# Token norms that sum channel tiles in pairs on other engines, and feed-forward products by token halves

**Profiler page.** How to read it: one execution, slowest core, us unless ns; L and a number is a source line. 1 busy time by engine, 2 the same in 40 slices (tenths; PEclk the granted TensorE clock), 3 DMA queues, 4 the chain that set the end, 5 groups by cost and what they waited for, 6 DMA issues and landing times. The chain is left out here.

```text
span 6379.0 us, 51312 instructions
## 1 busy us (share of the span) xinstructions
PE 5589.8 (88%) x17632; PEld 2508.9 (39%) x17632; DVE 4374.9 (69%) x5690; ACT 2516.8 (39%) x3268; POOL 3076.5 (48%) x1460
## 2 busy tenths in 40 slices
PE   6879988799888998789987899878998789987899
PEld 3343443434434344343433434334343344433434
DVE  3985649866497665966559675596656967479574
ACT  2533335333353333534335333453334534244332
POOL 1863518534285442844438353383534825258352
PEclk9999999999999999999999999999999999999999
DMA  3420024100241002410024100240003400034001
GB/s 130 145 77 0 1 87 145 70 1 21 77 144 60 0 27 82 144 50 0 27 90 145 40 1 27 100 148 27 1 27 110 152 14 1 27 123 142 10 1 40
DMA packets 101754, 401.01 MB, mean 63 GB/s; under 512 B 11464, under 2 KB 12512, under 8 KB 96864
## 3 DMA queue, kind: packets, MB, share of 16 engines
q1 hardware_dynamic: 101440, 397.20, 17.5%
HBM read 379.16 MB, written 17.99 MB: 62 GB/s over the span
## 5 line engine op out<-in xcount | busy, mean ns | idle before, releaser
L1608 POOL TENSOR_TENSOR arena<-arena 128x1024 f32<-128x1024 f32 x512 | 1206.0, 2360 | 1538.6 <-DVE arena L1337 1379.0
L1636 POOL TENSOR_TENSOR arena<-arena 128x1024 f32<-128x1024 f32 x448 | 1079.7, 2410 | 1483.4 <-ACT arena L1264 1430.6
L1337 DVE TENSOR_TENSOR_SCAN arena<-arena,ps 128x512 f32<-128x512 f32 x1024 | 1268.6, 1239 | 0.2
L692 PE MATMUL ps<-arena,ident 128*128 128x512 f32 x2048 | 988.5, 602 | 18.3 <-POOL arena L1608 18.3
L1077 ACT ACTIVATE arena<-arena,vecs 128x1024 f32<-128x1024 f32 x512 | 587.3, 1147 | 639.6 <-DVE arena L1337 636.5
L1264 ACT ACTIVATE arena<-ps 128x1024 f32<-128x1024 f32 x512 | 519.7, 1025 | 665.7 <-PE ps L877 647.7
L1480 DVE TENSOR_REDUCE maxima<-ps 128x1 f32<-128x1024 f32 x512 | 607.6, 1221 | 241.9 <-PE ps L854 237.3
L1317 DVE TENSOR_TENSOR ps<-arena,ps 128x512 f32<-128x512 f32 x1024 | 689.4, 674 | 33.3 <-PE ps L667 29.3
L667 PE MATMUL ps<-scans,sel 96*128 96x512 bf16 x1024 | 377.6, 399 | 364.9 <-DVE arena L1337 338.8
L875 PE MATMUL ps<-qk_parts 128*128 128x512 f32 x2048 | 621.1, 425 | 24.8 <-DVE arena L1493 14.8
L887 PE MATMUL ps<-arena 128*64 128x512 f32 x2048 | 522.3, 611 | 0.0
(11 more groups left out here) (162 smaller groups left out, 7363.1 us busy)
## 6 DMA issues: line engine op xcount, KB each, us to landing
arena<-c_rows SPq DMA_DIRECT2D x552, 512.0 KB, 3.6
arena<-in_x SPq DMA_DIRECT2D x34, 1024.0 KB, 8.8
arena<-in_fc SPq DMA_DIRECT2D x8, 2048.0 KB, 13.4
out<-arena SPq DMA_DIRECT2D x32, 512.0 KB, 2.8
arena<-in_proj SPq DMA_DIRECT2D x9, 1024.0 KB, 4.8
scans<-in_c SPq DMA_DIRECT2D x8, 1024.0 KB, 5.5
arena<-in_c SPq DMA_DIRECT2D x8, 1024.0 KB, 8.6
arena<-in_fc SPq DMA_DIRECT2D x1, 4096.0 KB
```

The source lines that it names most:

```text
L692: mm = pe.matmul(out, ident[:], HC[:, u % 3, BANK * k:BANK * k + BANK], start=False, stop=n == N_STATE - 1)
L1337: ins = nc.vector.tensor_tensor_scan(h[:, cs][:, w], DECAY[:, u % 2, cs][:, w], ring(t)[:, w], start, ALU.mult, ALU.add)
L1608: ins = nc.gpsimd.tensor_tensor(HC[:, u % 3, :], H[:, u % 3, :], CB[:, j % 3, :], ALU.mult)
L1636: nc.gpsimd.tensor_tensor(sums, PR[:, 0, :] if kt == 1 else sums, PR[:, i % 4, :], ALU.add).then_inc(den_pool.sem, 1)
```

**Timings so far.**

| what | before |
|---|---|
| device time, median of 3 runs | 6375.31 us (6374.62 to 6388.23) |
| the profiled execution's own time | 6380.64 us |
| its span in the trace | 6379.0 us |
| TensorE (PE) busy with matmuls | 5589.8 us, 88% of the span |
| VectorE (DVE) busy | 4374.9 us, 69% |
| GpSimd (POOL) busy | 3076.5 us, 48% |
| ScalarE (ACT) busy | 2516.8 us, 39% |
| mean granted TensorE clock | 0.969 of full speed |

**Reference program.**

```python
def _ln_t(v, eps=1e-5):
    m = jnp.mean(v, axis=-1, keepdims=True)
    s = jnp.var(v, axis=-1, keepdims=True)
    return (v - m) / jnp.sqrt(s + eps)

def _L1_ffn_ref(x, fc1_w, fc1_b, fc2_w, fc2_b):
    b, f, c = x.shape
    ll, lh, hl, hh = _haar_dwt2(x)          # ll = half the sum of a 2 x 2 block (tokens x channels)
    ll_up = _interp_linear_last(ll, c)
    h = jax.nn.gelu(jnp.einsum('bfc,hc->bfh', ll_up, fc1_w) + fc1_b, approximate=False)
    ll_new = jnp.einsum('bfh,oh->bfo', h, fc2_w) + fc2_b
    return _haar_idwt2(ll_new, lh, hl, hh)

x = x + _L0_conv_ref(_gn(x), ...)
t = _to_tokens(x)
t = t + _L1_attn_ref(_ln_t(t), ...)         # the first token norm
t = t + _L1_ffn_ref(_ln_t(t), ...)          # the second token norm
```

**Patch.** Four things change together.

- In every token norm TensorE multiplies two summed tiles where it multiplied four. For the means, GpSimd adds tiles 0 and 1 and VectorE tiles 2 and 3 (`add_pairs`, `add_pair`); for the variances, GpSimd adds the squares of tiles 0 and 1 and VectorE those of tiles 2 and 3 (`add_pairs`, `add_squares`).
- In the second norm `LL` is no longer made from the scaled tiles. VectorE adds the centred tiles (`add_bands`), multiplies the two sums by the reciprocal root and adds neighbours (`low_band`); the scaling of the four tiles comes after both halves of that. `LRS2` holds the second half's reciprocal root, and `LS` moves to another place.
- The first feed-forward products go by halves of the tokens for all 16 hidden tiles: `hidden_pair` does two hidden tiles for 256 columns of `LL` in one bank. Two pairs of the first half run ahead of the second half's variances. Before, 4 of the 16 tiles went by halves and 12 went over all 512 columns.
- The Gelu on ScalarE works on 256 columns at a time, and the second feed-forward products use banks 4 and 5 where they used 6 and 7.

```diff
 LL = region(8192, [DT, BANK])
-LS = region(9216, [DT, L1])
+LRS2 = region(28160, [BANK])
+LS = region(28672, [DT, L1])
 HM = region(9216, [HT, BANK])
...
 tn_sq = signal("tn_sq", 4)
+pair_pool = signal("pair_pool", 4 * 2)
+pair_dve = signal("pair_dve", 4)
+squares_dve = signal("squares_dve", 4)
 tn_dve = signal("tn_dve", 4 * 8)
...
 proj_dve = signal("proj_dve", 8)
-ll_dve = signal("ll_dve", 8)
+ll_dve = signal("ll_dve", 12)
 fc1_pe = signal("fc1_pe", HT)
...
+CENTRED_AT = (0, 8, 16, 20)
+SCALED_AT = (8, 16, 28, 32)
+FC1_BANKS = (2, 3, 0, 1, 6, 7)
+FC2_BANK = 4
...
             def token_means(which, i, cs):
+                k = which * 2 + i
                 pe.wait_ge(*(out_dve, proj_dve)[which](4 * i + 4))
-                for ct in range(CT):
-                    mm = pe.matmul(ps[:, 4 * i, :], ones_c[:], T[:, ct, cs], start=ct == 0, stop=ct == CT - 1)
-                mm.then_inc(tn_pe.sem, 1)
+                pe.wait_ge(*pair_pool(2 * k + 1))
+                pe.matmul(ps[:, 4 * i, :], ones_c[:], LSQ[:, CT * i, :], start=True, stop=False)
+                pe.wait_ge(*pair_dve(k + 1))
+                pe.matmul(ps[:, 4 * i, :], ones_c[:], LSQ[:, CT * i + 1, :], start=False, stop=True).then_inc(tn_pe.sem, 1)
...
                 k = which * 2 + i
-                for ct in range(CT):
-                    pe.wait_ge(*tn_act(6 * k + ct + 1))
-                    mm = pe.matmul(ps[:, 4 * i + 1, :], ones_c[:], LSQ[:, CT * i + ct, :], start=ct == 0, stop=ct == CT - 1)
-                mm.then_inc(tn_sq.sem, 1)
+                pe.wait_ge(*pair_pool(2 * k + 2))
+                pe.matmul(ps[:, 4 * i + 1, :], ones_c[:], LSQ[:, CT * i, :], start=True, stop=False)
+                pe.wait_ge(*squares_dve(k + 1))
+                pe.matmul(ps[:, 4 * i + 1, :], ones_c[:], LSQ[:, CT * i + 2, :], start=False, stop=True).then_inc(tn_sq.sem, 1)
...
                 kt, bank = V_TILES[n]
-                pe.wait_ge(*tn_dve(8 * (n // 4) + 8))
+                pe.wait_ge(*tn_dve(SCALED_AT[n // 4]))
                 if n >= 4:
...
+            def hidden_pair(p):
+                i, pair = divmod(p, HT // 2)
+                bank, cs = FC1_BANKS[p % 6], CHUNKS[i][1]
+                lc = slice(cs.start // 2, cs.stop // 2)
+                if p >= 6:
+                    pe.wait_ge(*fc1_act(p - 5))
+                for two in range(2):
+                    ht = 2 * pair + two
+                    for j in range(DT):
+                        mm = pe.matmul(ps[:, bank, BANK // 2 * two:BANK // 2 * two + BANK // 2], w1[:, j, P * ht:P * ht + P], LL[:, j, lc],
+                                       start=j == 0, stop=j == DT - 1)
+                mm.then_inc(fc1_pe.sem, 1)
+            pe.wait_ge(*ll_dve(6))
+            for p in range(2):
+                hidden_pair(p)
             token_variances(1, second)
-            for i in range(2):
-                pe.wait_ge(*ll_dve(4 * i + 4))
-                cs = CHUNKS[i][1]
-                lc = slice(cs.start // 2, cs.stop // 2)
-                for ht in range(4):
-                    for j in range(DT):
-                        mm = pe.matmul(ps[:, ht, lc], w1[:, j, P * ht:P * ht + P], LL[:, j, lc], start=j == 0, stop=j == DT - 1)
-                    if i == 1:
-                        mm.then_inc(fc1_pe.sem, 1)
-            for ht in range(4, HT):
-                if ht >= 6:
-                    pe.wait_ge(*fc1_act(ht - 5))
-                for j in range(DT):
-                    mm = pe.matmul(ps[:, ht % 6, :], w1[:, j, P * ht:P * ht + P], LL[:, j, :], start=j == 0, stop=j == DT - 1)
-                mm.then_inc(fc1_pe.sem, 1)
+            for p in range(2, HT // 2):
+                hidden_pair(p)
+            pe.wait_ge(*ll_dve(12))
+            for p in range(HT // 2, HT):
+                hidden_pair(p)
             pe.wait_ge(*w2_in(16))
...
                     if o == 0:
-                        pe.wait_ge(*fc1_act(ht + 1))
+                        pe.wait_ge(*fc1_act(HT // 2 + ht // 2 + 1))
                     elif ht in (0, 4):
                         group_means(pe, gn_next, ht // 4, 0)
-                    mm = pe.matmul(ps[:, 6 + o, :], W2[:, ht, P * o:P * o + P], HM[:, ht, :], start=ht == 0, stop=ht == HT - 1)
+                    mm = pe.matmul(ps[:, FC2_BANK + o, :], W2[:, ht, P * o:P * o + P], HM[:, ht, :], start=ht == 0, stop=ht == HT - 1)
                 mm.then_inc(fc2_pe.sem, 1)
...
                     for ct in range(CT):
-                        act.wait_ge(*tn_dve(8 * k + ct + 1))
+                        act.wait_ge(*tn_dve(CENTRED_AT[k] + ct + 1))
                         nc.scalar.activation(LSQ[:, CT * i + ct, :], TN[:, ct, cs], ACT.Square).then_inc(tn_act.sem, 1)
                     act.wait_ge(*tn_sq(k + 1))
-                    if i == 1:
-                        act.wait_ge(*tn_dve(8 * k))
-                    nc.scalar.activation(LRS, ps[:, 4 * i + 1, :], ACT.Ln, bias=LN_EPS).then_inc(tn_act.sem, 1)
+                    if k == 1:
+                        act.wait_ge(*tn_dve(SCALED_AT[0]))
+                    r = LRS2 if k == 3 else LRS
+                    nc.scalar.activation(r, ps[:, 4 * i + 1, :], ACT.Ln, bias=LN_EPS).then_inc(tn_act.sem, 1)
                     act.wait_ge(*tn_act(6 * k + 5))
-                    nc.scalar.activation(LRS, LRS, ACT.Exp, scale=-0.5).then_inc(tn_act.sem, 1)
+                    nc.scalar.activation(r, r, ACT.Exp, scale=-0.5).then_inc(tn_act.sem, 1)
...
             token_norm(1)
-            for ht in range(HT):
-                act.wait_ge(*fc1_pe(ht + 1))
-                nc.scalar.activation(HM[:, ht, :], ps[:, ht % 6, :], ACT.Gelu, bias=vec("fc1_b", ht), scale=0.5).then_inc(fc1_act.sem, 1)
+            for p in range(HT):
+                i, pair = divmod(p, HT // 2)
+                cs = CHUNKS[i][1]
+                act.wait_ge(*fc1_pe(p + 1))
+                for two in range(2):
+                    ht = 2 * pair + two
+                    ins = nc.scalar.activation(HM[:, ht, cs.start // 2:cs.stop // 2], ps[:, FC1_BANKS[p % 6], BANK // 2 * two:BANK // 2 * two + BANK // 2],
+                                               ACT.Gelu, bias=vec("fc1_b", ht), scale=0.5)
+                ins.then_inc(fc1_act.sem, 1)
             nc.scalar.preload_act_table_set(EXP_AND_LN)
...
+            def add_pair(which, i, cs):
+                dve.wait_ge(*(out_dve, proj_dve)[which](4 * i + 4))
+                nc.vector.tensor_tensor(LSQ[:, CT * i + 1, :], T[:, 2, cs], T[:, 3, cs], ALU.add).then_inc(pair_dve.sem, 1)
+            def add_squares(which, i):
+                dve.wait_ge(*tn_act(6 * (which * 2 + i) + 4))
+                nc.vector.tensor_tensor(LSQ[:, CT * i + 2, :], LSQ[:, CT * i + 2, :], LSQ[:, CT * i + 3, :], ALU.add).then_inc(squares_dve.sem, 1)
...
                 for ct in range(CT):
-                    nc.vector.tensor_tensor(TN[:, ct, cs], TN[:, ct, cs], LRS, ALU.mult).then_inc(tn_dve.sem, 1)
+                    nc.vector.tensor_tensor(TN[:, ct, cs], TN[:, ct, cs], LRS2 if which and i else LRS, ALU.mult).then_inc(tn_dve.sem, 1)
...
             add_residual(first, first_cs, range(CT), *out_steps)
+            add_pair(0, first, first_cs)
             token_center(0, first, first_cs)
-            add_residual(second, second_cs, range(CT), *out_steps)
+            add_residual(second, second_cs, range(2), *out_steps)
+            add_squares(0, first)
+            add_residual(second, second_cs, range(2, CT), *out_steps)
+            add_pair(0, second, second_cs)
             token_scale(0, first, first_cs)
             token_center(0, second, second_cs)
+            add_squares(0, second)
             token_scale(0, second, second_cs)
...
             add_residual(first, first_cs, range(CT), *proj_steps)
+            add_pair(1, first, first_cs)
             add_residual(second, second_cs, range(1), *proj_steps)
             token_center(1, first, first_cs)
-            add_residual(second, second_cs, range(1, CT), *proj_steps)
+            def add_bands(i, cs):
+                for j in range(DT):
+                    dve.wait_ge(*tn_dve(CENTRED_AT[2 + i] + j + 3))
+                    nc.vector.tensor_tensor(LS[:, j, cs], TN[:, j, cs], TN[:, j + 2, cs], ALU.add).then_inc(ll_dve.sem, 1)
+            def low_band(i, cs):
+                lc = slice(cs.start // 2, cs.stop // 2)
+                dve.wait_ge(*tn_act(6 * (2 + i) + 6))
+                for j in range(DT):
+                    dve.wait_ge(*ll_dve(6 * i + j + 1))
+                    nc.vector.tensor_tensor(LS[:, j, cs], LS[:, j, cs], LRS2 if i else LRS, ALU.mult).then_inc(ll_dve.sem, 1)
+                for j in range(DT):
+                    dve.wait_ge(*ll_dve(6 * i + j + 3))
+                    nc.vector.tensor_tensor(LL[:, j, lc], LS[:, j, cs.start:cs.stop:2], LS[:, j, cs.start + 1:cs.stop:2], ALU.add).then_inc(ll_dve.sem, 1)
+            add_residual(second, second_cs, range(1, CT - 1), *proj_steps)
+            add_squares(1, first)
```

(50 more changed lines are left out.)

**Forecast.** TensorE was taken to bound the kernel around both token norms. About 9 us saved in the second norm and 5 in the first, over eight images some 116 us, gave 6260 us, range 6238 to 6295.

**Outcome.** Change in run time: -1.8%.

The changed kernel took 6269.74 us (median of 4 runs, 6264.18 to 6276.03) against 6380.99 us for the kernel before (4 runs, 6374.62 to 6388.23). The ratio is 0.9824, with a 95% interval of 0.9808 to 0.9839. The profiled executions had spans of 6379.0 us before and 6267.7 us after, 111.3 us apart.

A forecast was written before the change was run, and what follows sets the result against it.

The forecast's parts named there:

- GpSimd's sums are cheap and TensorE doesn't wait for them: Both norms: GpSimd adds 512 columns in about 1.25 us, nearly all while TensorE is in a projection or waits for VectorE.
- The rival: Both norms: TensorE waits out eight GpSimd additions an image at 2.4 us each, about 6420 us; slower was given 0.03.
- The second norm, about 9 us an image: Second norm: 7 us of products and 4.1 of gaps saved, less 1.9 for a new gap and 0.5 allowed, about 9.
- a smaller new one: Second norm, ahead of the first pairs: a gap of some 1.9 us, waiting for logarithm, exponential, multiplications and additions.
- The allowance of 0.5 us for products of 256 columns: Second norm, first feed-forward products: 256 columns cost hardly more per column than longer ones; 0.5 us allowed.
- The first norm, about 5 us: Ahead of the values: 7 us of products saved, less 2 as the gap grows from 0.45 to about 2.5 us.
- The sum: Both norms together save 14 to 15 us an image, some 116 us in all.

**Why the prediction was right, and where a term was off.**

The forecast was 6260 us, 6238 to 6295, and the kernel took 6269.74.

**The main cause.** The kernel got faster because TensorE does half of the norm products: 1.71 us for a block that took 3.43, eight blocks an image, some 13.7 us. Around both norms TensorE's work follows with gaps of at most 2.43 us, so what is taken from it shortens these stretches as far as no new wait opens. In the second norm the new order keeps that wait small. There the stretch from the first means to the second feed-forward products fell from 56.2 us, or 57.9 in half of the images, to 47.3, which is 77.7 of the 111.3 us by which the profiled spans differ. The first norm gave 29.3 us. The runs show both parts at work: with the pair sums alone 42.5 us were saved, with the new order alone 33.9, and with both 106 to 111, by which measurement of the kernel before is taken.

**GpSimd's sums are cheap and TensorE doesn't wait for them: right.** An addition of 512 columns was forecast at 1.25 us, from 2.41 us for 1024. It took 1.27 us, and 1.65 in 8 of 64 cases. TensorE's only wait in the second half's variances was 0.38 us, and for VectorE. The rival, TensorE waiting out eight additions an image at 2.4 us each for about 6420 us, didn't come.

**The second norm, about 9 us an image: right in mechanism, and short for half of the images.** The forecast was that half of the products go, that the two old gaps close and that a smaller new one opens. 6.9 us of products went, and gaps of 4.1 us shrank to 2.0 (the new one was sized at 1.9 us and was 1.63, with 0.38 more). That is 9.0, against 8.87 measured where the clock had been full before. The allowance of 0.5 us for products of 256 columns wasn't needed: all first products together take 27.7 us, and 27.8 in the mixed order before. In the other four images the kernel before had run sixteen instructions at the lower clock behind its gap of 2.43 us (5.41 us for 3.72), which the change took away; those images gained 10.55 us. The forecast was read from an image that didn't have it.

**The first norm, about 5 us: the term that was mis-sized.** The step said that the gap ahead of the value products grows from 0.45 to about 2.5 us. That was right (2.16 us), and so was the reason, VectorE's four scalings of 2.50 us behind the exponential. What the step left out is what TensorE does after such a gap. In seven of eight images the eight value instructions behind it took 5.40 us for 3.70 (5.38 in one); in the last image the granted clock was 0.68 over these 5.3 us. So 6.87 us of products less, 1.71 of gap and 1.70 of clock leaves 3.46 us, which is what was measured (36.00 to 32.55); in the one image at full clock it was 5.15. With the gap filled by two needless products the values took 3.70 us in all eight images, so that gap brought the clock down there. But the kernel as a whole took 6267.42 us, no less, because other values 38 us later then took 5.2 to 5.4 us for 3.70. The Trainium skill ("TensorE: Matmul & The Clock Gate", "What's actually happening") says that the clock is gated to one of two states, half or full. The trace agrees: within the stretch of 0.68 the granted clock was 0.50 for at least 2 us and 1.00 at both ends.

**The sum, in part by luck.** 14 to 15 us an image were forecast, some 116 in all. Measured were 3.7 and 9.7 us on the mean in the two norms, and 0.5 in the rest of the image, 111.3 in all. The total is nearer than its terms: the lower clock, which the forecast didn't price, took some 12 us in the first norm and 3 more behind it, and gave 6.7 back in the second norm, and 3.4 us came ahead of the first norm of the first image, where the change does nothing.

**Why the order matters more than its own gain.** In the second norm the pairs alone saved 14.6 us over eight images and the order alone 41.7, but both 77.7. The order without the pairs closes the gaps, 4.4 us an image at full clock, and then TensorE has no more idle time to give there. The pairs without the order shorten TensorE's work by 6.9 us in the second norm and give 1.4, since VectorE's scaling of one half and centring of the next, 2.5 us each, still stand ahead of ScalarE's squares: the wait ahead of the variances becomes 5.37 us, and the variances behind it run at the lower clock (3.62 us for 1.71 in the last image). When only the first feed-forward products went back to their old order, that wait was 4.84 us and the kernel 36.5 us slower than the changed one. Whether running two pairs early would do without halving the other tiles was not run.

**What to carry to other kernels.**

Taking work off the engine that bounds a stage paid here only as far as other work of that engine was ready to fill the wait that came up behind it (1.4 us of 6.9 without the new order): move independent work ahead of that wait in the same change. Price a new gap on TensorE with the half-speed stretch that may follow it (1.7 us here for a gap of 2.2), and read several repeats of a loop before taking one as typical. A fix for one such stretch has to be judged by the whole time, since the loss can turn up at the next gap.

**What the runs showed of the hardware that was not expected.**

The granted clock doesn't follow the length of the gap alone. A gap of 2.43 us in the kernel before was followed by the lower clock in four images and not in the other four. Two gaps close together, about 0.68 and 1.48 us, stand 36 to 40 us behind the first value products of the attention in all images of all kernels. The value products behind these two gaps took 3.70 us in all eight images of the kernel before and of the new order without the pairs, and 5.2 to 5.4 us in all eight with the filling products. In the three other kernels with pair sums they were slow (4.87 to 6.57 us) in just the five of 24 images whose first value products had run at full clock. So with the pair sums each image pays once, at one place or the other. What decides was not settled.

VectorE and GpSimd hold each other up where their additions overlap. In the changed kernel GpSimd's addition of squares and VectorE's sums of centred tiles overlap in the second half of the second norm:

```profile
5431.30 1.27 POOL L1690 TENSOR_TENSOR arena<-arena 128x512 f32<-128x512 f32 x1 [11.67 <-ACT arena L1238]
```

```profile
5430.48 1.27 DVE L1472 TENSOR_TENSOR arena<-arena,ps 128x512 f32<-128x512 f32 x2
5431.68 2.05 DVE L1573 TENSOR_TENSOR arena<-arena 128x512 f32<-128x512 f32 x2
```

The two sums of L1573 take 1.28 us where nothing overlaps them and took 2.05 here. One such addition in every image took 1.45 us, where the median is 0.68; without any pair sums on GpSimd all 32 took 0.68 to 0.69. The other way round, GpSimd's addition of tiles 0 and 1 took 1.64 to 1.65 us in the second half of the first norm, in all eight images, where it began some 0.17 us after VectorE's addition of squares (470.75 and 470.58 us in the first image); the other 24 took 1.26 to 1.27. The Trainium skill ("SBUF — State Buffer", "Who interferes with whom") says that a VectorE instruction with two inputs in SBUF contends with a GpSimd instruction that reads SBUF, that the shared ports are an exclusive lock, and that the order of issue decides who is blocked. The trace agrees in size: in both cases the addition that began later is the longer one, and VectorE's, started at 5431.68 and 1.45 us long, ends about 0.56 us after GpSimd's (5432.57). The subtractions of L1472, whose second input lies in PSUM, took at most 0.69 us in all 128 cases, 32 of them beside a GpSimd addition. VectorE's sum of squares came later by this, since ScalarE's squares were done at 5432.42 and it began at 5433.65. The 0.38 us for which TensorE waited for it lie within the 0.77 us lost; that they would go without the overlap was not run.
